# Reordering the left operands at the first chunk edge, loading the first operands in pieces, and moving one low part to VectorE

## What was changed

The first operands (A11 of chunk 0 and the first right quarter) come in six pieces on two DMA queues, and VectorE makes their low parts; before, A11 came whole and the quarter in two halves, whose low parts GpSimd made. At the edge from chunk 0 to chunk 1, VectorE forms no sums before `add_c12`; it forms S1, S2 and S3 after weighing C12, and S4 after weighing C21. The left high parts follow in the order A11, A12, S1, A22, S2, S3, S4; GpSimd makes the low parts of S2, S3 and A22, VectorE those of A11, A12, S1 and S4, the last in step 8; `gate_parts` no longer waits for S4. In the later chunks VectorE instead of GpSimd makes the low part of W22 in steps 1 to 6 of a chunk, counted from 0.

```diff
...
 OF_W11, OF_W21, OF_W12, OF_W22, OF_T2, OF_T3, OF_NEXT_W21 = range(7)
 PLACE = {W11: OF_W11, T1: OF_W12, W22: OF_W22, T2: OF_T2, T3: OF_T3}
+
+LEFT, RIGHT = range(2)
+FIRST_PIECES = ((LEFT, 0), (RIGHT, 0), (RIGHT, 1), (LEFT, 1), (RIGHT, 2), (RIGHT, 3))
+FIRST_FOR_K = tuple(FIRST_PIECES.index((RIGHT, k)) + 1 for k in range(4))
 LEFT_OF_QUARTER = ((A11, A21), (A12, A22), (A11, A21), (A12, A22))
-LEFT_ORDER = ((A11, A21, A12, A22, S1, S2, S4, S3),) + (tuple(range(7)),) * 3
-LOW_BY_POOL = ((S3,), (A22, S4), (A22, S4), (A22, S4))
-LOW_BY_DVE = ((A11, A21, A12, A22, S1, S2, S4),) + ((A11, A12, S1, S2, S3),) * 3
+LEFT_ORDER = ((A21, A12, A22, S1, S2, S4, S3), (A11, A12, S1, A22, S2, S3, S4)) + (tuple(range(7)),) * 2
+LOW_BY_POOL = ((S3,), (A22, S2, S3), (A22, S4), (A22, S4))
+LOW_BY_DVE = ((A21, A12, A22, S1, S2, S4), (A11, A12, S1, S4)) + ((A11, A12, S1, S2, S3),) * 2
...
         def low_on_dve(m):
-            return FIRST <= m < operand(STEPS - 1, 0) and step_of(m)[1] == W22
+            if not FIRST <= m < EXPERT_RIGHTS:
+                return False
+            S, j = step_of(m)
+            return j == W22 and (S < STEPS - 1 or S > STEPS and 0 < S % STEPS < STEPS - 1)
         came, heads, lows, lows_by_dve = {}, [0], [0], [0]
         loads = dict.fromkeys(raw_in, 0)
         for m in range(RIGHTS):
-            if not summed(m):
+            if m and not summed(m):
                 loads[slot(m)] += 16 if m < EXPERT_RIGHTS else P // B * 16
                 came[m] = loads[slot(m)]
-            heads.append(heads[m] + high_pieces(m))
-            lows.append(lows[m] + (0 if low_on_dve(m) else pieces(m)))
+            heads.append(heads[m] + (high_pieces(m) if m else 0))
+            lows.append(lows[m] + (pieces(m) if m and not low_on_dve(m) else 0))
             lows_by_dve.append(lows_by_dve[m] + low_on_dve(m))
...
             engine.wait_ge(bank_read, relus[S, k, h])
+        def first_piece(of, at):
+            tile, some = (gated[:, 0, :, 0:HALF_ROWS], 2) if of == LEFT else (raw[0][:, :, :], 1)
+            high, low = (left_high[A11], left_low[A11]) if of == LEFT else (right_high[0], right_low[0])
+            k = slice(at * some, (at + 1) * some)
+            return tile[:, k, :], high[:, k, :], low[:, k, :]
+
+        def first_piece_in(engine, of, at):
+            tile = first_piece(of, at)[0]
+            if of == LEFT:
+                source = x[0, :, at * 2:at * 2 + 2, 0:HALF_ROWS]
+            else:
+                source = we[0, :, at:at + 1, :]
+            engine.dma_start(tile, source).then_inc(first_in[of, at], 16)
+
         def wait_low(engine, m, piece=None):
-            if low_on_dve(m):
+            if m == OF_W11:
+                engine.wait_ge(first_low_made, len(FIRST_PIECES))
+            elif low_on_dve(m):
                 engine.wait_ge(low_by_dve, lows_by_dve[m + 1])
...
                     gated_to_dram(S, i)
-            load_x0(0, 0)
-            first_load(OF_W11)
+            for of, at in FIRST_PIECES[0::2]:
+                first_piece_in(sp, of, at)
             load_x0(0, 1)
+            first_load(OF_W21)
             load_x0(1, 0)
-            first_load(OF_W21)
             load_x0(1, 1)
...
                                ).then_inc(spare_sum[j], 16)
-            for m in range(FIRST):
+            for m in range(1, FIRST):
                 right_lows(m)
...
                     if m == operand(S, T2):
                         left_lows(S // STEPS, A22)
-                    if m == operand(S, T3):
+                        if S == STEPS:
+                            left_lows(1, S2)
+                            left_lows(1, S3)
+                    if m == operand(S, T3) and S > STEPS:
                         left_lows(S // STEPS, S4)
-                right_lows(m)
+                if not low_on_dve(m):
+                    right_lows(m)
                 if m == operand(STEPS, T4):
...
                 right_highs(operand(1, T2))
-            left_highs(0, A11)
-            right_highs(OF_W11)
+            for of, at in FIRST_PIECES[1::2]:
+                first_piece_in(act, of, at)
+            for of, at in FIRST_PIECES:
+                whole, high_part, _ = first_piece(of, at)
+                act.wait_ge(first_in[of, at], 16)
+                nc.scalar.activation(high_part, whole, ACT.Copy).then_inc(first_high_made, 1)
             left_highs(0, A21)
+            right_highs(OF_W21)
             left_highs(0, A12)
-            right_highs(OF_W21)
             left_highs(0, A22)
...
                 copy_p5(S, 0)
                 copy_p5(S, 1)
+                if S == STEPS:
+                    left_highs(1, S4)
                 if S >= STEPS:
...
                 else:
                     right_highs(at + 5)
-                    for j in range(1, 5):
-                        next_left(S, j)
+                    next_left(S, A12)
                 for h in range(2):
                     act.wait_ge(c12_added, step(S, h))
                     relu_of(bank_e[h])
-                next_left(S, 5)
+                if S >= STEPS:
+                    next_left(S, 5)
                 for h in range(2):
                     act.wait_ge(job_done, job(S, 6, h))
                     relu_of(bank_b[S % 2][h])
-                next_left(S, 6)
+                if S < STEPS:
+                    for j in (S1, A22, S2, S3):
+                        next_left(S, j)
+                else:
+                    next_left(S, A22)
                 right_highs(at + 6)
...
                 return wait_piece
+            def wait_first_piece(k):
+                pe.wait_ge(first_low_made, FIRST_FOR_K[k])
+
             def first_quarter(o, i, bank):
                 j = LEFT_OF_QUARTER[o][i // 2]
                 rows = slice(i % 2 * P, (i % 2 + 1) * P)
-                if o < 2 and i % 2 == 0:
+                if o < 2 and i % 2 == 0 and j != A11:
                     wait_left_low(pe, 0, j)
                 product(bank, left_high[left_of(j)][:, :, rows], left_low[left_of(j)][:, :, rows], o,
-                        o in (OF_W11, OF_W12), pieces_of_right(o) if i == 0 else None).then_inc(job_done, 1)
+                        o in (OF_W11, OF_W12), (pieces_of_right(o) if o else wait_first_piece) if i == 0 else None
+                        ).then_inc(job_done, 1)
...
             def gate_parts_copied(c, banks):
+                if c:
+                    dve.wait_ge(sums_made, sums(c, S4))
                 for h in range(2):
...
                     gate_parts_copied(c, bank_b[(S + 1) % 2])
                     softmax(c, bank_b[(S + 1) % 2][0])
+                if S == STEPS:
+                    left_lows(1, S4)
                 for h in range(2):
                     weigh(S, C11, h, bank_a[h])
-                if 1 <= S < STEPS - 1:
+                if low_on_dve(operand(S, W22)):
                     w22_lows(S)
...
                     gt_lows(3)
                     turn(4)
-                if edge and c == 0:
-                    left_lows(1, A12)
-                    for j in SUMS:
-                        x_sum(1, j)
                 if edge and c:
                     left_lows(c + 1, S2)
                 add_c12(S, 0)
                 add_c12(S, 1)
                 if edge and c == 0:
-                    left_lows(1, S1)
+                    left_lows(1, A12)
                 if edge and c:
...
                     gt_lows(5)
                 if edge and c == 0:
-                    left_lows(1, S2)
+                    x_sum(1, S1)
+                    x_sum(1, S2)
+                    left_lows(1, S1)
+                    x_sum(1, S3)
                 for h in range(2):
                     weigh(S, C21, h, bank_b[S % 2][h])
                 if edge and c == 0:
-                    left_lows(1, S3)
+                    x_sum(1, S4)
                 if final:
...
             nc.vector.tensor_tensor(fold[:, :], ident[0:2 * GATES, 0:GATES], ident[0:2 * GATES, GATES:2 * GATES],
                                     ALU.add).then_inc(fold_made, 1)
-            for j in (A11, A21, A12, A22):
+            for n, piece in enumerate(FIRST_PIECES):
+                whole, high_part, low_part = first_piece(*piece)
+                dve.wait_ge(first_high_made, n + 1)
+                nc.vector.tensor_tensor(low_part, whole, high_part.bitcast(F32), ALU.subtract).then_inc(first_low_made, 1)
+            for j in (A21, A12, A22):
                 left_lows(0, j)
             dve.wait_ge(wg_high_made, 1)
             nc.vector.tensor_tensor(wg_split[:, :, GATES:2 * GATES], wg_raw, wg_split[:, :, 0:GATES].bitcast(F32),
...
```

More of the change, by code:

```diff
@@ L121, in mmoe_kernel @@
         raw_in = {b: sem(f"raw_in{b}") for b in (*range(RING), OF_NEXT_W21)}
-        half_in = sem("half_in")
-        x0_in = [sem(f"x0_in{q}") for q in range(4)]
+        first_in = {piece: sem(f"first_in{piece[0]}{piece[1]}") for piece in FIRST_PIECES}
+        first_high_made = sem("first_high_made")
```

(20 more changed lines are left out.)

## What the kernel has to compute

```python
# x: (2048, 1024), We: (8, 1024, 1024), Wg: (4, 8, 1024), Wt1: (4, 512, 1024), Wt2: (4, 512), all float32
expert_out = jax.nn.relu(jnp.einsum('bd,ehd->bhe', x, We))
gate = jax.nn.softmax(jnp.einsum('bd,ted->bet', x, Wg), axis=1)
gated = jnp.einsum('bhe,bet->bht', expert_out, gate)
h1 = jax.nn.relu(jnp.einsum('bht,tkh->bkt', gated, Wt1))
out = jnp.einsum('bkt,tk->bt', h1, Wt2)
```

## The kernel as it stood

| | before |
|---|---|
| measured, median of 3 | 1633.3 us (1632.93 to 1635.02) |
| the profiled execution | 1633.24 us, span 1631.5 us |
| PE busy | 1604.5 us (98%) |
| DVE / ACT / POOL busy | 1202.6 / 800.3 / 1096.4 us |
| PE's waits that the profile names | 9.7, 7.1, 5.7 and 1.7 us |

### Profiler output for the unedited kernel

One profiled execution on the slowest core, in us unless ns is written; L12 is line 12 of the kernel. 1 busy time (PEld: TensorE's weight loads), 2 busy tenths in 40 slices (PEclk: granted clock), 3 DMA queues, 4 the chain that ended last, 5 costly groups with the idle time before them and its releaser, 6 DMA issues.

```text
span 1631.5 us, 18916 instructions
## 1 busy us (share of the span) xinstructions
PE 1604.5 (98%) x7120; PEld 1328.8 (81%) x7120; DVE 1202.6 (74%) x1618; ACT 800.3 (49%) x882; POOL 1096.4 (67%) x323
## 2 busy tenths in 40 slices
PE   7999999969999999999999999999999999999999
PEld 6888888858888888888888888888888888888887
DVE  6888888887667779876687798766667869566651
ACT  5566656645555555555555564555556323122210
POOL 5777888968888888988888888888888402020000
PEclk9999999989999999999999999999999999999999
DMA  6888988777667655755685547659756695334320
GB/s 249 269 245 251 355 265 268 253 229 248 213 251 276 214 193 194 253 205 187 241 300 201 189 170 266 208 200 293 275 184 198 192 223 144 102 85 116 91 65 2
DMA packets 114412, 341.16 MB, mean 209 GB/s; under 512 B 9360, under 2 KB 77072, under 8 KB 77328
## 3 DMA queue, kind: packets, MB, share of 16 engines
q1 hardware_dynamic: 111728, 321.06, 58.5%
q0 software_dynamic: 2592, 18.88, 6.0%
HBM read 273.81 MB, written 71.34 MB: 212 GB/s over the span
## 4 chain that ended last, share of the span: by engine, by line
PE 94%; DVE 3%; issue 2%; DMA 0%; ACT 0%; POOL 0%; SPq 0%; DVEq 0%
PE bank_b L786 17%; PE bank_b L790 17%; PE bank_b L788 17%; PE bank_e L786 9%; PE bank_e L790 9%; PE bank_e L788 9%; PE bank_a L786 5%; PE bank_a L790 5%; PE bank_a L788 5%; DVE gated L1029 1%; DVE left_low L971 1%; PE bank_b L843 1%; PE bank_b L845 1%; DVE x_raw L966 0%; DMA raw<-we 0%
## 5 line engine op out<-in xcount | busy, mean ns | idle before, releaser
L522 POOL TENSOR_TENSOR right_low<-raw,right_high 128x2048 fp32r<-128x2048 f32 (+1 forms) x251 | 967.3, 3874 | 318.6 <-ACT right_high L599 318.2
L786 PE MATMUL bank_b<-right_high,left_high 128*128 128x512 f32 x1280 | 498.4, 389 | 0.0
L788 PE MATMUL bank_b<-right_low,left_high 128*128 128x512 f32 x1280 | 498.1, 389 | 0.0
L790 PE MATMUL bank_b<-right_high,left_low 128*128 128x512 f32 x1280 | 498.0, 389 | 0.0
L599 ACT ACTIVATE right_high<-raw 128x2048 fp32r<-128x2048 f32 (+1 forms) x239 | 401.2, 1695 | 54.9 <-PE bank_e L790 43.9
L790 PEld LDWEIGHTS bank_b<-right_high,left_low 128*128 128x128 f32 x1280 | 240.3, 188 | 50.0
L788 PEld LDWEIGHTS bank_b<-right_low,left_high 128*128 128x128 f32 x1280 | 240.3, 188 | 49.7
L786 PEld LDWEIGHTS bank_b<-right_high,left_high 128*128 128x128 f32 x1280 | 240.3, 188 | 49.7
L1029 DVE SCALAR_TENSOR_TENSOR gated<-bank_a,gate,gated 128x512 f32<-128x512 f32 x384 | 256.9, 742 | 2.1 <-ACT bank_a L648 1.8
L786 PE MATMUL bank_e<-right_high,left_high 128*128 128x512 f32 x640 | 250.8, 392 | 5.7 <-DVE gated L1029 5.7
L788 PE MATMUL bank_e<-right_low,left_high 128*128 128x512 f32 x640 | 250.2, 391 | 0.0
(11 more groups left out here) (70 smaller groups left out, 1427.7 us busy)
## 6 DMA issues: line engine op xcount, KB each, us to landing
raw<-spare SPq DMA_DIRECT2D x96, 1024.0 KB, 4.8
raw<-we SPq DMA_DIRECT2D x93, 1024.0 KB, 5.3
blocks<-gated SPq DMA_DIRECT2D x32, 1024.0 KB, 8.7
x_raw<-blocks SPq DMA_DIRECT2D x256, 128.0 KB, 2.8
spare<-x_raw SPq DMA_DIRECT2D x18, 1024.0 KB, 6.0
spare<-raw SPq DMA_DIRECT2D x11, 1024.0 KB, 7.0
raw<-wt SPq DMA_DIRECT2D x32, 256.0 KB, 6.0
raw<-we POOLq DMA_DIRECT2D x7, 1024.0 KB, 8.3
```

Of the source, the lines that this page charges most:

```text
L522: nc.gpsimd.tensor_tensor(right_low[b][:, k, :], slots[slot(m)][:, k, :], right_high[b][:, k, :].bitcast(F32), ALU.subtract).then_inc(low_ ...
L786: nc.tensor.matmul(bank[:, :], lhs_high[:, k, :], right_high[b][:, k, :], start=opens and k == 0, stop=False, skip_group_check=not opens)
L788: nc.tensor.matmul(bank[:, :], lhs_high[:, k, :], right_low[b][:, k, :], start=False, stop=False, skip_group_check=not opens)
L790: last = nc.tensor.matmul(bank[:, :], lhs_low[:, k, :], right_high[b][:, k, :], start=False, stop=k == KQ - 1, skip_group_check=not opens)
```

## A guess before measuring

TensorE was taken to bound the kernel, busy for 1604.5 of 1631.5 us. From 1633.3 us, 13.7 us at the first chunk edge and 3.4 us at the start were subtracted, giving 1616.2 us, range 1611 to 1622.

## On the chip

New time over old: 0.9918, so faster.

The changed kernel takes 1619.9 us (median of 4 runs, 1619.73 to 1622.06) against 1633.7 us; the ratio is 0.9918, 95% interval 0.9901 to 0.9935. The profiled execution took 1619.96 us, its span is 1617.8 us against 1631.5 us.

What follows compares the result with a forecast made beforehand.

Steps and rivals of the forecast that it cites:

- The edge, forecast 13.7 us: First chunk edge: weighing C12 before the sums removes waits and slow restarts of 16.7 us, less 3 us kept: 13.7 us gained.
- both waits (5.3 and 7.1 us): First chunk edge: TensorE waits 5.3 us for the third product's bank, 7.1 us for the last left low part.
- two restarts at the 1.2 GHz level: First chunk edge: slow matmuls after each of the two waits, costing 2.5 us and 1.8 us.
- the 3 us set aside: First chunk edge: waits left for a tighter chain of S1 and GpSimd's low parts around the gate products, 3 us.
- The start, forecast 3.4 us: Kernel start: a quarter-sized piece on VectorE and smaller first loads let the first matmul begin near 6.3 instead of 9.7 us.
- W22's low part on VectorE in the later chunks, forecast nothing: Later chunks: moves work between engines that TensorE does not wait for there; nothing counted.

Runs made afterwards that it cites:

- the edge alone: The kernel before with only the new order at the first chunk edge and the gate's narrower wait: 1622.6 us against 1633.2 us, ratio 0.9931.

## Afterwards

### Why the prediction was right on the edge and 3.7 us too low in all

The forecast was 1616.2 us (1611 to 1622); the kernel takes 1619.9 us. Both the sign and the range held; the gain was 13.7 us where 17.1 us were forecast.

**Main cause.** Most of the gain is the new order at the first chunk edge: VectorE adds and weighs C12 before it forms the sums of the next chunk. With that order alone in the kernel before, and the gate products freed from waiting for S4, the kernel took 1622.6 us against 1633.2 us, 10.6 us of the 13.7. The first operands in pieces alone made 1632.8 against 1633.3 us, no difference beyond the noise. The changed kernel gained some 2.6 us more than these two together; no run says why, and executions of one program differ by up to 3.5 us. Freeing the gate products from S4 could not have done it at the first edge of the kernel before: their 7.1 us ended at 359.6 us with VectorE's low part of S3, and GpSimd's of S4 had ended at 354.0 us:

```profile
350.64 3.34 POOL L515 TENSOR_TENSOR left_low<-x_raw,left_high 128x1024 fp32r<-128x1024 f32 x1
356.95 2.58 DVE L971 TENSOR_TENSOR left_low<-x_raw,left_high 128x1024 fp32r<-128x1024 f32 x1
```

The new order needs it all the same, since S4's low part comes there behind the softmax of these products. Whether the order of the sums alone would do, without two low parts moved to GpSimd, was not measured.

**The edge, forecast 13.7 us: right in its mechanism; in the last digit by luck.** From the first matmul to the gate logits of the edge the kernel before takes 369.09 - 9.70 = 359.39 us, the changed one 352.61 - 6.90 = 345.71 us, 13.68 us less. The forecast had taken both waits (5.3 and 7.1 us) and two restarts at the 1.2 GHz level out and left 3 us. In the kernel before the restarts were such: 14 matmuls took 6.1 us where 3.2 is the full pace, and 19 smaller ones 4.15 us where 2.3 is, so 2.9 and 1.9 us lost against 2.5 and 1.8 us forecast. What is left is one wait of 2.0 us, for GpSimd's three left low parts, which the forecast had named, and a slow restart (clock 0.51 for 3.4 us, some 1.6 us lost): 3.6 us for the 3 us set aside. That it came out to the digit is luck, since this restart was slow in some kernels with the new order and not in others, and step 1 waited in some and not in others. From the gate logits of step 0 to those of the edge the changed kernel took 13.7 us less than the kernel before, the five other kernels with the new order 10.8 to 15.2 us less.

**The start, forecast 3.4 us: mis-sized, and alone not passed on.** The first matmul came 2.8 us earlier in the changed kernel, at 6.90 us: ScalarE and VectorE took 0.6 to 0.7 us for each piece, and the first piece was on the chip at 4.9 us. It was forecast for 6.3 us. The step "let it begin earlier: 3.4 us gained" also took the start's gain for the kernel's. With the pieces alone 2.4 us went in and 0.5 us came out. One part was lost in step 1, where TensorE waits for a load that is issued behind VectorE's and ScalarE's work and takes 16.0 us: ScalarE used it at 55.88 us, against 55.65 us before. The other was lost at the old edge, whose first wait grew from 5.3 to 6.3 us, since it ends with VectorE's sums and they with GpSimd, which works without a pause from 286 us on. In the profiled changed kernel that load was used at 54.39 us and step 1 had no wait; in the four other profiles of kernels with the pieces that had the wait it was used at 55.88 to 56.35 us. Step 1 took 1.3 to 1.9 us longer in these four. Their first matmul came at 7.10 to 7.34 us; the two kernels with the pieces that had no such wait began at 6.90 and 6.91 us. It may be why executions of one program differ by some 2 us, but only one execution of each was profiled.

**The missing term: 4.1 us given back in steps 8 and 9.** The forecast stopped at the gate products. From the edge's logits to those of the next the changed kernel takes 315.8 us where the kernel before took 312.3 us, 3.5 us more, though 0.6 us were saved there at the second edge's gate products. Two causes stand in a row. S4's low part, moved to VectorE behind the softmax, took 5.5 us there beside GpSimd's work, ended at 363.6 us and held a product 1.2 us. And VectorE may not overwrite the gated tiles before they are stored. It came to the last of them at 372.8 us, 9 us earlier than the 381.9 us of the kernel before. The store was issued 10 us earlier too, at 358.27 instead of 368.26 us, but it took 18.6 us instead of 8.7 us and so landed at the same time, at 376.9 against 377.0 us. It took 17.7 to 19.5 us in all four kernels that have the new order and issue it there; what made it slow is not shown. VectorE stood 4.1 us, and its backlog held TensorE 1.5 us in step 9. These two waits make 2.7 of the 4.1 us; the rest was not taken apart. With the new order alone the stretch took 319.3 us, so what is given back comes with the order. With S4 alone moved ahead its stall went but VectorE waited until the same 376.7 us, TensorE's wait in step 9 was 3.0 us with a slow clock behind it, and the time was 1624.6 us. With the stores alone ahead the wait of step 9 went, S4's stayed, and ScalarE's copy held TensorE 1.6 us in step 8 (1621.4 us). With both, no wait over 0.3 us was left behind the gate products, the stretch was 3.7 us shorter and the kernel took 1618.0 us. Had the forecast asked when the stores land that VectorE's earlier weighing overwrites, it would have found this term.

**W22's low part on VectorE in the later chunks, forecast nothing: right as far as the profiles show.** With this part undone VectorE was busy 41 us less and GpSimd 69 us more, and from the second edge to the third the kernel takes 311.70 us with and without it. The medians, 1619.9 and 1622.8 us, differ all the same, though the fastest executions, 1619.7 and 1620.0 us, do not; the profiles are 3.3 us apart, 2.4 us of it before the first edge's gate products, up to where the two programs do the same, and 0.9 us in step 9, where this part's share is not shown.

**A small gain that the forecast lacked.** At the second and third edge the gate products had waited 0.9 us each for S4's low part; they now wait 0.2 us. The interval between these edges went from 312.3 to 311.7 us. It stays with W22's part undone and with the new order alone, and it is not there with the first operands in pieces alone, so it comes from the narrower wait.

In all, by the profiles: 2.8 at the start, 13.7 at the edge, -3.5 up to the second edge, 0.6 up to the third, 13.6 us.

### What to carry to other kernels

When an engine is let go earlier at one place, follow it to the next buffer that it will overwrite, and ask when the transfer that reads it lands, not when it is issued: here a store issued 10 us earlier landed no earlier, and an engine that had never waited for it stood 4.1 us. Two stalls in a row hide each other, and removing one alone may only lengthen the next; try both. Microseconds saved at a kernel's start count only where no load or other engine's unbroken chain meets TensorE before the end.

### What the runs showed of the hardware

VectorE's operations with two operands in SBUF stretch beside GpSimd's: two sums of 128x1024 took 2.47 us together at 331.63 us, with GpSimd idle, and one took 5.04 us at 343.79 us, ending at 348.8 us, about 1 us behind the end of GpSimd's low part, which had started at 343.18 us and takes 4.6 us. GpSimd's next low part, started at 347.7 us, took 5.6 us, 1 us longer. Weighing, with one operand in PSUM, took 0.74 us either way. This is what the Trainium skill's page "SBUF — State Buffer", section "SBUF: two separate sides", says of a VectorE instruction with two inputs in SBUF beside a GpSimd instruction that reads SBUF: the one that starts first holds a shared port pair for the whole instruction, and the other is blocked. The trace agrees.

The clock after a wait did not go by the wait's length alone. After 2.0 us ahead of the gate products it was 0.51 in the changed kernel, and 1.00 in the kernel with the edge alone, where that wait was 2.03 us. In step 9 a wait of 2.4 us with W22's part undone left it at 1.00, one of 1.9 us with the new order alone was followed, 1.3 us later, by 0.52 for 3.4 us, and one of 3.0 us with S4 moved by 0.50. At the start, the slow stretch was 14 matmuls (6.0 us) in the kernels before and after, 7 (3.1 us) with the new order alone and 8 (3.5 us) with the pieces alone. There the granted clock of the windows reads 1.00 all the same; the stretch shows in the pace, 0.43 us a matmul against 0.23 us, which at the edge goes with 0.50.

A store of 1 MB landed after 8.7 us in the median, and after 18.6 us where several loads and a DMA of GpSimd's were under way and the DMA engines moved 360 GB/s.
